# Issuing the attention scores of two blocks as one sequence that alternates between row halves and PSUM banks

### Which function is being tuned?

```python
Qh = Q.reshape(B, S, H, Dh).transpose(0, 2, 1, 3)
Kh = K.reshape(B, S, H, Dh).transpose(0, 2, 1, 3)
scores = jnp.einsum('bhqd,bhkd->bhqk', Qh, Kh) / jnp.sqrt(jnp.float32(Dh))
attn = jax.nn.softmax(scores, axis=-1)
ctx = jnp.einsum('bhqk,bhkd->bhqd', attn, Vh)
```

### What does the change do?

The function `scores` handles blocks c0 and c0+1 in one call. It waits once for both: block c0+1's wait (reads of batch's block c0) is now in front of both blocks. The matmuls alternate between the row halves (c0 even: score, other half: maximum) and between the four banks. The step calls it twice, for (0, 1) and (2, 3), instead of four times. The matmuls themselves and their number are as before.

```diff
-            def scores(j, c):
-
-                b, a = j, j + 2
+            def scores(j, c0):
+
+                b, a, c1 = j, j + 2, c0 + 1
...
-                    need(pe, s["ex"], b.times(4, c - 1))
+                    need(pe, s["ex"], b.times(4, c0))
...
-                    need(pe, s["mx"], a.times(4, c - 1))
-                for h in range(HC):
-                    out_cols = slice(h * S, (h + 1) * S)
-                    to = bank[2 + c % 2][:, out_cols]
+                    need(pe, s["mx"], a.times(4, c0))
+
+                def score(c, h):
                     if live(b):
...
-                        pe.matmul(to, k_[rows_, cols], q_[rows_, cols], start=True, stop=False)
+                        pe.matmul(bank[2 + c % 2][:, h * S:(h + 1) * S], k_[rows_, cols], q_[rows_, cols],
+                                  start=True, stop=False)
+
+                def score_for_max(c, h):
                     if live(a):
...
+                        mm = pe.matmul(bank[c % 2][:, h * S:(h + 1) * S], q_[rows_, cols], k_[rows_, cols],
+                                       start=True, stop=True)
                         if h == HC - 1:
                             mm.then_inc(s["s1"], 1)
+
+                def less_maximum(c, h):
                     if live(b):
-                        mm = pe.matmul(to, pick[rows_, head // 2, :], nT[b.base % 4][rows_, :], start=False, stop=True)
+                        head = heads_of(c)[h]
+                        rows_ = head_rows(head)
+                        mm = pe.matmul(bank[2 + c % 2][:, h * S:(h + 1) * S], pick[rows_, head // 2, :],
+                                       nT[b.base % 4][rows_, :], start=False, stop=True)
                         if h == HC - 1:
                             mm.then_inc(s["s2"], 1)
+
+                for h in range(HC):
+                    score(c0, h)
+                    score_for_max(c0, h)
+                    score_for_max(c1, h)
+                    score(c1, h)
+                    less_maximum(c0, h)
+                    less_maximum(c1, h)
...
                 scores(j, 0)
-                scores(j, 1)
...
                 scores(j, 2)
-                scores(j, 3)
```

More of the change, by code:

```diff
@@ L1263, in _ @@
             pe.wait_ge(s["kr_done"], 1)
-            def scores(j, c):
-                b, a = j, j + 2
+            def scores(j, c0):
+                b, a, c1 = j, j + 2, c0 + 1
                 if live(b):
-                    if c == 0:
+                    if c0 == 0:
                         if b.base == 0:
@@ L1288, in scores @@
                         q_, k_, i = pair_tiles(b)
-                        pe.matmul(to, k_[rows_, cols], q_[rows_, cols], start=True, stop=False)
+                        pe.matmul(bank[2 + c % 2][:, h * S:(h + 1) * S], k_[rows_, cols], q_[rows_, cols],
+                                  start=True, stop=False)
+                def score_for_max(c, h):
                     if live(a):
-                        other = heads_for_max(c)[h]
+                        head = heads_for_max(c)[h]
+                        rows_, cols = head_rows(head), head_cols(a, head)
                         q_, k_, i = pair_tiles(a)
-                        mm = pe.matmul(bank[c % 2][:, out_cols], q_[head_rows(other), head_cols(a, other)],
-                                       k_[head_rows(other), head_cols(a, other)], start=True, stop=True)
+                        mm = pe.matmul(bank[c % 2][:, h * S:(h + 1) * S], q_[rows_, cols], k_[rows_, cols],
+                                       start=True, stop=True)
                         if h == HC - 1:
                             mm.then_inc(s["s1"], 1)
+                def less_maximum(c, h):
                     if live(b):
-                        mm = pe.matmul(to, pick[rows_, head // 2, :], nT[b.base % 4][rows_, :], start=False, stop=True)
+                        head = heads_of(c)[h]
+                        rows_ = head_rows(head)
+                        mm = pe.matmul(bank[2 + c % 2][:, h * S:(h + 1) * S], pick[rows_, head // 2, :],
+                                       nT[b.base % 4][rows_, :], start=False, stop=True)
                         if h == HC - 1:
                             mm.then_inc(s["s2"], 1)
+                for h in range(HC):
[5 more added lines that the diff above has]
+                    less_maximum(c1, h)
             def times_v(b, c):
```

### Where does the old version spend its time?

One profiled execution on the slowest core, in us unless ns is written; L12 is line 12 of the kernel. 1 busy time (PEld: TensorE's weight loads), 2 busy tenths in 40 slices (PEclk: granted clock), 3 DMA queues, 4 the chain that ended last, 5 costly groups with the idle time before them and its releaser, 6 DMA issues.

```text
span 420.0 us, 12635 instructions
## 1 busy us (share of the span) xinstructions
PE 340.3 (81%) x4290; PEld 291.2 (69%) x4290; DVE 263.4 (63%) x817; ACT 241.7 (58%) x580; POOL 237.0 (56%) x398
## 2 busy tenths in 40 slices
PE   5609997998989898989798309999999999999400
PEld 4306675776767676767576208999999999999400
DVE  6707787698888779788533414555555555555467
ACT  4622886888687877666443104555555555555254
POOL 3770333436878874777755740666666666666500
PEclk9955999899999989899755556999999999999955
DMA  5999999999878496954122014333423334231098
GB/s 163 313 273 333 310 347 275 330 293 304 193 172 237 118 234 152 228 112 120 43 75 77 33 54 128 103 95 114 124 76 102 91 104 128 71 101 44 18 335 265
DMA packets 80773, 70.22 MB, mean 167 GB/s; under 512 B 7005, under 2 KB 68583, under 8 KB 80720
## 3 DMA queue, kind: packets, MB, share of 16 engines
q1 hardware_dynamic: 76112, 61.13, 52.7%
q0 software_dynamic: 4608, 8.40, 6.3%
HBM read 31.43 MB, written 39.26 MB: 168 GB/s over the span
## 4 chain that ended last, share of the span: by engine, by line
PE 37%; issue 24%; POOL 22%; DMA 7%; SPq 4%; DVE 3%; ACT 2%; POOLq 1%; DVEq 0%; ACTq 0%
PE bank L1446 17%; POOL slots_d L632 12%; PE bank L1410 5%; PE bank L1411 5%; PE bank L1412 5%; PE bank L1420 2%; POOL vare L613 2%; POOL minus L615 2%; DMA va<-result_d 2%; DMA k_stack_d<-kp 1%; POOL shift L621 1%; DMA q_stack_d<-qp 1%; SPq L373 1%; SPq L395 1%; DVE xr L1178 1%
## 5 line engine op out<-in xcount | busy, mean ns | idle before, releaser
L674 POOL DMA_INDIRECT result_d<-rows x80 | 78.5, 981 | 55.7 <-issue 55.4
L948 DVE TENSOR_REDUCE mr<-bank 128x4 f32<-128x512 f32 x128 | 83.9, 678 | 25.8 <-PE bank L1293 24.8
L762 ACT ACTIVATE pr<-bank 128x512 f32<-128x512 f32 x128 | 74.1, 601 | 25.3 <-PE bank L1298 24.7
L632 POOL DMA_INDIRECT slots_d<-rows,slot x64 | 65.1, 1017 | 22.3 <-issue 22.0
L1446 PE MATMUL bank<-w,va 128*128 128x128 f32 x640 | 77.6, 275 | 0.0
L1289 PE MATMUL bank<-qs,ks 48*128 48x128 bf16 x512 | 65.6, 231 | 13.5 <-ACT pr L762 6.1
L1446 PEld LDWEIGHTS bank<-w,va 128*128 128x128 f32 x640 | 74.8, 192 | 0.0
L1144 DVE SCALAR_TENSOR_TENSOR va<-bank,va 128x512 f32<-128x512 f32 x80 | 54.6, 691 | 22.6 <-ACT va L849 21.8
L1289 PEld LDWEIGHTS bank<-qs,ks 48*128 48x128 bf16 x512 | 44.6, 100 | 29.9 <-issue 18.1
L1298 PE MATMUL bank<-nT,pick 48*128 48x128 bf16 x512 | 65.3, 231 | 0.0
L1293 PE MATMUL bank<-ks,qs 48*128 48x128 bf16 x512 | 53.5, 233 | 10.2 <-DMA ks<-k_stack_d 10.2
(11 more groups left out here) (137 smaller groups left out, 662.1 us busy)
## 6 DMA issues: line engine op xcount, KB each, us to landing
slots_d<-empty SPq DMA_DIRECT2D x40, 264.0 KB, 5.1
qs<-q_stack_d SPq DMA_DIRECT2D x32, 192.0 KB, 5.4
ks<-k_stack_d SPq DMA_DIRECT2D x32, 192.0 KB, 5.6
rows<-slots_d SPq DMA_DIRECT2D x40, 132.0 KB, 2.8
result_d<-zeros SPq DMA_DIRECT2D x8, 512.0 KB
k_stack_d<-kp SPq DMA_DIRECT2D x8, 384.0 KB
q_stack_d<-qp SPq DMA_DIRECT2D x8, 384.0 KB
w<-in_L_ffn_c_fc SPq DMA_DIRECT2D x9, 256.0 KB
```

What stands on the lines that cost most here:

```text
L632: pool.indirect_dma_start(slots_d, bass.IndirectOffsetOnAxis(ap=slot[:, b, k:k + 1], axis=0), rows[:, b, :], None, bounds_check=E * 2 * N ...
L674: pool.indirect_dma_start(result_d, bass.IndirectOffsetOnAxis(ap=br[v % (2 * NCH)][:, t, D:D + 1].bitcast(I32), axis=0), ys[v % NCH][:, t, ...
L762: act.activation(pr[c][:], bank[2 + c % 2][:], ACT.Exp, scale=SCALE).then_inc(s["ex"], 1)
L948: dve.tensor_reduce(mr[b.base % 2][:, at:at + HC], bank[c % 2][:].rearrange("p (h k) -> p h k", h=HC), AX.X, ALU.max).then_inc(s["mx"], 1)
```

### How long did it take before?

| | before |
|---|---|
| time, median of 3 | 420.85 us (420.75 to 421.28) |
| profiled execution, its time | 421.75 us |
| profiled execution, its span | 420.0 us |
| TensorE matmul busy | 340.3 us (81%) |
| VectorE busy | 263.4 us (63%) |
| ScalarE busy | 241.7 us (58%) |
| GpSimd busy | 237.0 us (56%) |
| score matmuls for the exponential (L1289), 512 | 65.6 us busy, 231 ns each; 13.5 us idle before them |
| score matmuls for the maximum (L1293), 512 | 53.5 us busy, 233 ns each; 10.2 us idle before them |
| matmuls that subtract the maximum (L1298), 512 | 65.3 us busy, 231 ns each; no idle before them |

### Did it help?

New time over old: 1.0189, so slower.

| | before | after |
|---|---|---|
| time, median of 6 runs each | 421.0 us (415.57 to 421.68) | 424.91 us (423.14 to 427.75) |
| ratio | | 1.0189 [1.0141, 1.0237] |
| profiled execution, its time | 421.75 us | 427.75 us |
| its span | 420.0 us | 425.9 us |
| first expert matmul of the second layer starts | 259.1 us | 265.4 us |

What follows compares the result with a forecast made beforehand. TensorE was not taken as alone at the limit: GpSimd, full DMA engines, VectorE and ScalarE also bound stretches. Of 5 us gain before 100 us added waits take most, leaving 1 us: 419.8 us, range 416 to 424.5.

Steps and rivals of the forecast that it cites:

- 0.24 us less on TensorE for each pair: Attention-stage score matmuls: two blocks as one take 0.66 us against 0.90, for 64 pairs at most 15 us on TensorE.
- 5 us of them as what could reach the end before 100 us: Attention stage before 100 us: eleven or so steps could give 11 x 2 x 0.24 = 5 us.
- the pair waits for both engines and for both earlier blocks: Pair start in attention: waits until ScalarE and VectorE read both earlier blocks; claimed to take most of the 5 us.
- The other side, 425 us: VectorE's statistics between the first two maxima: 0.2 us more in some 20 steps gives 425 us; slower had chance 0.37.
- GpSimd as the pace from 100 us on: Attention, 100 to 220 us: GpSimd busy 89 of 120 us, 9.3 us waiting for VectorE; at most some 9 us gain.

### Why was the prediction wrong?

The prediction was 419.8 us, in a range of 416 to 424.5 us, faster; measured were 424.91 us beside 421.0 and a ratio of 1.0189 [1.0141, 1.0237], slower. The quotient of the medians is 1.009; both move with the clock that TensorE was granted, which differed from execution to execution. Where a cost "at the same clock" is given, it is an estimate: a straight line of time against mean granted clock, through all executions of the kernels that were measured beside the same before. By it the changed kernel is 7.5 us [6.3, 8.7] and, in a second measurement, 7.0 us [5.8, 8.1] slower. By the medians of these two it is 4.2 and 1.8 us slower; its executions had the higher clock (medians 0.888 and 0.890, before 0.869).

**The step that failed: 0.24 us less on TensorE for each pair.** The score matmuls run on two halves of TensorE's rows at a time (in one such pair of blocks the first of either half start at 84.53 and 84.54 us); a block puts eight matmuls on one half and four on the other, and a pair alternated puts twelve on each. The prediction took one block's eight slots on its loaded half (0.45 us), doubled them to 0.90, and set 0.66 us for the pair against that. But two blocks that follow each other have opposite parities, and where one half has done its four matmuls it starts on the next block while the other half still has its own to do. In the trace of before such a pair already reaches the next matmul after 0.79 us; the alternating order needs 0.78 us. The gain is 0.01 us for each of 64 pairs, under 1 us in all, where up to 15 us on TensorE had been put in, and 5 us of them as what could reach the end before 100 us. The block that was measured for the estimate ran by itself: the other block of its pair had started 1.75 us earlier, and TensorE idled 1.15 us for ScalarE between them. Where blocks stand apart like this, joining them does shorten TensorE's busy time, but TensorE was waiting there. The Trainium skill, "TensorE: Matmul & The Clock Gate", section "Step-by-step: what each phase is for", says that matmuls stay in program order and only weight loads are pulled ahead; by the starts on record this trace does not agree: six score matmuls had started by about 84.9 us, where the first block has four and its last subtraction, earlier in the program than two of the six, starts only at about 84.93. The measurement decides: the halves don't wait for each other's starts.

**The main cause of the loss: the pair waits for both engines and for both earlier blocks.** Before, one bank of each kind could be filled while the other was read; now both are filled only when both were read, a double buffer turned into a single one of twice the size. With this joint wait put alone into the kernel before, and the matmuls in their old order, the kernel took 422.65 us beside 421.82, ratio 1.0101 [1.0052, 1.0149], which is 4.0 us [3.2, 4.8] at the same clock, and TensorE's wait for VectorE in front of the scores rose from 3.7 to 15.4 us (19.6 in the changed kernel). The wait for VectorE's maxima alone gave a ratio of 0.9961 [0.9923, 1.0] and 0.1 us [-0.6, 0.9] at the same clock, so it is covered by other work. The wait for ScalarE's exponentials alone gave 0.9966 [0.9925, 1.0008], but 2.2 us [1.4, 2.9] at the same clock; the ratio misses that. Together they cost 1.7 us [0.6, 2.8] more than the two alone add up to. The prediction named this wait rightly and let it take most of 5 us, with 1 us left; that is near the 4.0 us measured, though nothing in it worked the number out. But there was no gain to take it from.

**What had no term in the sum: the first block's results come later.** It makes up about the other half of the loss. In the alternating order the first exponential starts 0.86 us after the pair and not 0.65, the first maximum 0.77 and not 0.61. With the old order and only these two signals delayed, the medians were nearly equal (421.23 and 420.98 us) and the ratio 1.0099 [1.0051, 1.0146]; at the same clock it cost 2.3 us [1.3, 3.3]. With the joint wait and the delayed signals together the kernel took 429.83 us at a low clock (median 0.864), ratio 1.0109 [1.0023, 1.0196], and showed the loop and the waits of the changed kernel; at the same clock it was 7.4 us [6.7, 8.3] slower than before, as the changed kernel is with 7.0 and 7.5. So the joint wait and the late results account for the loss without the alternation itself, within the 1 us or so of these intervals; ratios and medians alone would not show that.

**The other side, 425 us, was named with half of its mechanism.** That it came near the measured 424.91 is in part luck. It was to come by VectorE's statistics between the first two maxima, with 0.2 us more in some 20 steps. The loop exists: pairs stand 2.60 us apart where they stood 2.23 apart. But with the statistics moved behind the second maximum the distance fell to 2.2 us and the kernel took 427.27 us, with a ratio of 1.0075 [1.0021, 1.0129] beside 1.0189 [1.0125, 1.0252] for the changed kernel beside it; at the same granted clock the move gave 0.8 us [-0.3, 1.9] of the 7.0. VectorE's loop doesn't carry the loss alone: with it shortened, TensorE's wait for VectorE fell from 19.7 to 8.0 us, and its wait for ScalarE rose from 6.5 to 13.4 us.

**GpSimd as the pace from 100 us on** was a bound on what can be gained, and no gain tested it. It did not keep the loss away: its wait for VectorE from 100 to 220 us rose from 9.3 to 17.8 us. The last exponential started at 223.1 us before and at 231.1 us after, and of these 8.0 us the expert stage still saw 6.3 (its first second-layer matmul at 265.4 and not 259.1 us).

### What carries over to other kernels?

Before two short sequences are merged to fill an engine better, measure in the trace what they cost where they already run back to back; a single one, taken by itself and doubled, hides the overlap that is there. Merging them turns two buffers into one: write down the loop from the start of the merged work over each reader to the next start, and compare it with the present distance of starts. Two waits can cost more together than each alone adds up to, so test the sum and not only the parts. And where a kernel's executions spread with the granted clock, compare them at the same clock: here the medians hid costs of 2 us and more, and the ratios one of them.

### What did the runs show that was not expected?

The two row halves of TensorE ran on independently across the border of two blocks: in the trace of before a block's matmuls on the free half started at about 84.79 us, while the block ahead had two of its four subtractions still to start on the other half. The results seem to be handed on in the order of the program all the same, an inference from two durations. The maxima's last matmul of the first block starts at 84.72 us, 0.19 us after the pair's first, but in traces of this order the waiting reduction starts 0.61 us after the pair, that is 0.42 us after such a matmul. It fits the score matmul that stands ahead of it in the program and starts at 0.35 us, with 0.22 us for itself and 0.04 to start the reader; the exponential fits its own last matmul in the same way (0.40, 0.22 and 0.03 make its 0.65 us).

The kernel's own spread goes with the granted clock: executions of the kernel before took 413.84 us at 0.899 and 426.94 us at 0.854. The clock's median also differed between kernels: 0.869 to 0.873 for before, 0.888 and 0.890 for the changed kernel, 0.864 with the joint wait and late results. What sets it is not shown.
